# Attention of a decoder layer: transposed rows from the host, key-tile sums on GpSimd, and another order of the work around the scores

### What is the reference?

```python
# x: (8, 256, 512); 16 query heads, 4 key heads of 32; i, j: positions
h = layernorm(x)
Q, V = h @ Wq, h @ Wv
K = rmsnorm(V); Q = rmsnorm(Q)              # by head, over 32
p = softmax(Q @ K.T)                        # the mask (j > i) & (j <= i - 64) is empty
x = x + rmsnorm((p @ V) @ Wo)
```

### What does the change do?

- The host also passes x transposed (xt). The rows go to the value and query products as they are; the mean is taken out by centring Wv and Wq by their column sums, and for the first batch by centring the rows themselves. The inverse deviation goes into the norm's epsilon for query and key, and into the values on GpSimd. Row transposes, their copies and the normed rows go away.
- The scores go by query half first, then key head, then key tile. GpSimd adds the two key tiles of the exponentials, and the weight sums go over the result.
- Weight and value sums of the first half, and its reciprocal, stand between the scores. The second half's reciprocal is split in two, behind the low query parts.
- The projection goes by k, with key transposes and the transpose of the second normed rows between its halves; residual and second norm move into the next turn. ScalarE's weight sums move behind the copies of query and key.
- Turn 0 now makes batch 1's values and queries itself.

Of the diff, the core; the removed lines stand in the kernel above and are left out.

```diff
--- before.py
+++ after.py
+    NH = HKV + HQ
...
     xn2 = sb("xn2", [P, TT, C])
+    sq = sb("sq", [P, TT, NH * DH])
...
+    xt_first, xt_s = m.qo[:, :, 0, :], m.qo[:, :, B - 1, :]
...
+    pts = sb("pts", [P, 6, C])
...
+    norms = TB[:, 1, :].rearrange("p (a t n) -> p a t n", t=TT, n=P // 2)
+    ssq, ve2, gr, nt = (norms[:, a, :, 0:NH] for a in range(4))
+    value_bank, weight_bank = (OB[:, 0, :], SB[:, 1, :]), (OB[:, 1, :], SB[:, 0, :])
...
+        return n // 2 % HKV, n % 2, n // (2 * HKV)
...
+        def next_rows(i):
+            wait(sp, s_q, i, 2)
+            sp.dma_start(xt_s, xt[bass.ds(i + 1, 1)].rearrange("o p k t -> (o p) k t")).then_inc(d_xt.sem, 16)
...
+        def column_sums(bank, w, done):
             for k in range(CK):
+                mm = pe.matmul(bank, m.ones[:], w[:, k, :], start=(k == 0), stop=(k == CK - 1))
+            mm.then_inc(done.sem, 1)
...
+        def q_transpose(i, after=True):
             wait(pe, s_klo, i, 1)
             for t in range(TT):
                 wait(pe, s_qn, i, t + 1)
+                if after and t == 0:
+                    wait(pe, s_q2e, i - 2, 1)
                 for k in range(CK):
                     mm = pe.transpose(TB[:, t, k * P:(k + 1) * P], qn[:, t, k * P:(k + 1) * P], m.ident[:])
                 mm.then_inc(s_qt.sem, 1)
+        def k_transpose(i):
...
+        def sum_weights(i, gp, has_prev):
+            wait(pe, s_ps, i, HKV * (gp + 1))
+            if gp == 0 and has_prev:
+                wait(pe, s_x1, i - 1, 2)
+            for kv in range(HKV):
+                mm = pe.matmul(weight_bank[gp][kv * DH:(kv + 1) * DH, :], m.ones[:, 0:DH], pts[:, (gp * HKV + kv) % 6, :],
+                               start=True, stop=True)
+            mm.then_inc(s_den.sem, 1)
+        def sum_values(i, gp, s, has_prev):
+            if s == 0:
+                wait(pe, s_e, i, 2 * HKV * (gp + 1))
+            if s == 0 and gp == 0:
+                wait(pe, s_vo, i, 1)
+                if has_prev:
+                    wait(pe, s_x1, i - 1, 1)
+            for kv in range(HKV):
+                mm = pe.matmul(value_bank[gp][kv * DH:(kv + 1) * DH, :], vo[:, s, kv * DH:(kv + 1) * DH],
+                               pt[:, s, kv, gp * C:(gp + 1) * C], start=(s == 0), stop=(s == TT - 1))
+            if s == TT - 1:
                 mm.then_inc(s_pv.sem, 1)
+        def project(i, k):
+            wait(pe, s_y, i, max(k, 1))
             for t in range(TT):
+                mm = pe.matmul(OB[:, t, :], yt[:, k, t * P:(t + 1) * P], wo_s[:, k, :],
+                               start=(k == 0), stop=(k == CK - 1))
+                if k == CK - 1:
+                    mm.then_inc(s_wo.sem, 1)
         def turn(i, has_prev=True, has_next=True):
             scores(i, 0)
             scores(i, 1)
             for t in range(TT):
+                if has_next:
+                    v(i + 1, t)
                 scores(i, 2 + t)
             for n in range(TT * CK):
+                if has_next:
                     q(i + 1, n // CK, n % CK)
+                if n == 6:
+                    sum_weights(i, 0, has_prev)
+                scores(i, 4 + n)
+            scores(i, 12)
+            sum_values(i, 0, 0, has_prev)
+            scores(i, 13)
+            sum_values(i, 0, 1, has_prev)
+            scores(i, 14)
+            if has_prev:
+                q2_transpose(i - 1, 0, has_next)
+            scores(i, 15)
+            for s in range(TT):
+                sum_values(i, 1, s, has_prev)
+            sum_weights(i, 1, has_prev)
+            if has_next:
+                q_transpose(i + 1, after=has_prev)
             if not has_prev:
+                pe.wait_ge(d_wo.sem, 16)
+            for k in range(2):
+                project(i, k)
             if has_next:
+                k_transpose(i + 1)
             else:
                 pe.wait_ge(c_sum.sem, 1)
                 pe.matmul(MB[:, 0, 0:3], m.ones[:], wsum[:], start=True, stop=True).then_inc(c_tot.sem, 1)
+            if has_prev:
+                q2_transpose(i - 1, 1, has_next)
+            for k in range(2, CK):
+                project(i, k)
...
+        pe.wait_ge(c_ones.sem, 1)
+        pe.wait_ge(d_xt0.sem, 16)
+        column_sums(OB[:, 0, 0:T], xt_first, c_xsum)
+        pe.wait_ge(d_wv.sem, 16)
+        pe.wait_ge(c_xc.sem, CK)
         for t in range(TT):
+            v(0, t, rows=xt_first)
         pe.wait_ge(d_wq.sem, 16)
         for n in range(TT * CK):
+            q(0, n // CK, n % CK, rows=xt_first)
+        column_sums(SB[:, 1, 0:P], wv_s, c_wvsum)
+        column_sums(SB[:, 0, :], wq_s, c_wqsum)
+        pe.wait_ge(c_ident.sem, 2)
+        q_transpose(0, after=False)
+        k_transpose(0)
+        pe.wait_ge(c_wv.sem, 1)
+        pe.wait_ge(c_wq.sem, CK)
...
         def turn(i, has_prev=True, has_next=True):
+            for n in range(3):
                 exponential(i, n)
             if has_next:
                 if has_prev:
+                    wait(act, s_sso, i - 1, 2)
+                k_square(i + 1)
+            exponential(i, 3)
+            if has_next:
+                k_high(i + 1)
+            exponential(i, 4)
+            if has_next:
+                v_copy(i + 1)
+            for n in range(5, 8):
+                exponential(i, n)
+            if has_next:
+                q_square(i + 1, 0)
+            for n in range(8, 11):
+                exponential(i, n)
+            if has_next:
+                q_square(i + 1, 1)
+            for n in range(11, 16):
+                exponential(i, n)
+            if has_prev:
+                q2_out(i - 1, 0)
+            if has_next:
                 qk_out(i + 1)
+            if has_prev:
+                q2_out(i - 1, 1)
+            if has_next and has_prev:
+                weight_sums(i)
             project(i, has_prev)
+        k_square(0)
+        k_high(0)
+        v_copy(0, first=True)
         for t in range(TT):
             q_square(0, t)
         qk_out(0)
...
+        def rows_var(i, first=False):
+            if not first:
+                wait(dve, s_rs1, i - 1, 1)
             layer_norm_stats(i, stats, mv, ve1, s_bn1, s_mv1, s_ve1)
+            nc.vector.tensor_scalar(ev1[:], mv[:, :, 1], LN_EPS, RMS_EPS, ALU.add, ALU.mult).then_inc(s_ev1.sem, 1)
+        def centre(w, sums, summed, done):
+            dve.wait_ge(summed.sem, 1)
+            nc.vector.scalar_tensor_tensor(w, sums, -1.0 / C, w, ALU.mult, ALU.add).then_inc(done.sem, 1)
...
+        def qk_sums(i, t, after=False):
+            wait(dve, s_sq, i, t + 2)
+            if after:
+                wait(dve, s_q2e, i - 3, 2)
+            nc.vector.tensor_reduce(ssq[:, t, :], sq[:, t, :].rearrange("p (n d) -> p n d", d=DH),
+                                    AX.X, ALU.add).then_inc(s_ssq.sem, 1)
         def qk_norms(i):
             wait(dve, s_ssq, i, 2)
+            wait(dve, s_ev1, i, 1)
...
+        pieces = ((0, 0, C), (1, 0, C // 2), (1, C // 2, C))
+        def invert_sums(i, n):
+            gp, a, b = pieces[n]
             wait(dve, s_den, i, gp + 1)
+            nc.vector.reciprocal(y[:, gp * C + a:gp * C + b], weight_bank[gp][:, a:b]).then_inc(s_rd.sem, 1)
+        def outputs(i, n):
+            gp, a, b = pieces[n]
             wait(dve, s_pv, i, gp + 1)
+            wait(dve, s_rd, i, n + 1)
+            nc.vector.tensor_tensor(y[:, gp * C + a:gp * C + b], value_bank[gp][:, a:b], y[:, gp * C + a:gp * C + b],
+                                    ALU.mult).then_inc(s_y.sem, 1)
...
+        def turn(i, has_prev=True, has_next=True, more=True, older=True):
+            if has_prev:
+                residual(i - 1)
             if has_next:
                 k_low(i + 1)
+            if has_prev:
+                residual_norm(i - 1)
+            if has_next:
+                qk_sums(i + 1, 0, after=older)
+                invert_sums(i, 0)
+                qk_sums(i + 1, 1)
                 qk_norms(i + 1)
+                q_normalise(i + 1)
             else:
                 weight_sums()
+                invert_sums(i, 0)
             outputs(i, 0)
             if has_next:
                 q_low(i + 1)
+            for n in (1, 2):
+                invert_sums(i, n)
+                outputs(i, n)
+            if has_next:
+                k_scales(i + 1)
             else:
                 weight_means()
+            if more:
+                rows_var(i + 2)
...
+        for k in range(CK):
+            centre(xt_first[:, k, :], OB[:, 0, 0:T], c_xsum, c_xc)
         dve.wait_ge(d_x0.sem, 16)
+        rows_var(0, first=True)
         k_low(0)
+        for t in range(TT):
+            qk_sums(0, t)
         qk_norms(0)
         q_normalise(0)
         k_scales(0, first=True)
         q_low(0)
+        centre(wv_s[:], SB[:, 1:2, 0:P].broadcast_to([P, CK, P]), c_wvsum, c_wv)
+        for k in range(CK):
+            centre(wq_s[:, k, :], SB[:, 0, :], c_wqsum, c_wq)
+        dve.wait_ge(d_x1.sem, 16)
+        rows_var(1)
```

(154 more changed lines are left out.)

132 lines of the change are left out of this document (29 added, 103 removed).

### What does the profiler show before the change?

One profiled execution on the slowest core, in us unless ns is written; L12 is line 12 of the kernel. 1 busy time (PEld: TensorE's weight loads), 2 busy tenths in 40 slices (PEclk: granted clock), 3 DMA queues, 4 the chain that ended last, 5 costly groups with the idle time before them and its releaser, 6 DMA issues.

```text
span 664.5 us, 10361 instructions
## 1 busy us (share of the span) xinstructions
PE 604.7 (91%) x2741; PEld 336.7 (51%) x2758; DVE 470.2 (71%) x919; ACT 462.7 (70%) x799; POOL 276.8 (42%) x263
## 2 busy tenths in 40 slices
PE   5899999999999998989999999994689999999976
PEld 3535454545364543357777777772244444444332
DVE  3456767575757474536787787789799998989860
ACT  2364666666666665238888889874689888888970
POOL 1000000101010000236777777752587777777761
PEclk9959999999999998889999999996899999999997
DMA  8563144545353627125566566542035354443434
GB/s 300 163 195 87 40 103 151 112 140 125 128 130 122 148 107 161 45 63 166 162 192 170 162 188 185 164 128 79 24 65 120 95 118 98 101 96 87 95 75 100
DMA packets 83752, 82.89 MB, mean 125 GB/s; under 512 B 46160, under 2 KB 57936, under 8 KB 83600
## 3 DMA queue, kind: packets, MB, share of 16 engines
q1 hardware_dynamic: 83728, 82.61, 46.2%
HBM read 47.51 MB, written 4.28 MB: 78 GB/s over the span
## 4 chain that ended last, share of the span: by engine, by line
PE 30%; DVE 8%; POOL 6%; issue 6%; DMA 2%; ACT 1%; DVEq 1%; POOLq 0%; ACTq 0%; SPq 0%
PE ps L713 21%; PE ps L1083 5%; PE ps L1098 4%; POOL big L1340 3%; DMA act8t<-ys 2%; DVE toep L1225 2%; POOL ys L1348 2%; DVE st L1177 1%; DVE qo L766 1%; DVE ot L1263 1%; DVE x_all L1172 1%; POOL r L1336 1%; DVE mb L1229 1%; ACT kv L1122 0%; ACT kv L1120 0%
## 5 line engine op out<-in xcount | busy, mean ns | idle before, releaser
L713 PE MATMUL ps<-kv,toep 128*128 128x288 f32 x640 | 157.3, 409 | 1.2 <-PEq L1411 1.1
L713 PEld LDWEIGHTS ps<-kv,toep 128*128 128x128 f32 x640 | 122.1, 191 | 36.3 <-issue 2.6
L1098 PE MATMUL ps<-wt,xqt 128*128 128x512 bf16 x496 | 119.5, 386 | 14.2 <-DVE toep L1225 6.8
L1340 POOL TENSOR_TENSOR big<-toep,wst 128x512 f32<-128x512 f32 x64 | 83.0, 1299 | 50.3 <-DVE toep L1225 50.3
L401 ACT ACTIVATE big<-ps,kscale 128x512 f32<-128x512 f32 x128 | 84.9, 695 | 13.7 <-PE ps L251 12.0
L251 PE MATMUL ps<-qx,kx 128*128 128x512 f32 x128 | 78.1, 638 | 11.2 <-ACT big L401 10.6
L1098 PEld LDWEIGHTS ps<-wt,xqt 128*128 128x128 bf16 x512 | 49.4, 99 | 75.9 <-DVE toep L1225 13.4
L766 DVE TENSOR_REDUCE qo<-big 128x2048 f32 (+1 forms) x32 | 72.2, 2257 | 0.0
L1083 PE MATMUL ps<-wt,act8t 128*128 128x512 bf16 x255 | 60.7, 392 | 9.0 <-DMA act8t<-ys 8.0
L701 POOL TENSOR_TENSOR kv<-ctx 128x768 f32<-128x768 f32 (+1 forms) x32 | 52.7, 1646 | 37.3 <-PE ps L713 28.4
L755 DVE TENSOR_TENSOR big<-ps,qd 128x1024 f32<-128x1024 f32 x32 | 39.2, 1224 | 37.2 <-ACT ys L845 34.8
(11 more groups left out here) (120 smaller groups left out, 968.2 us busy)
## 6 DMA issues: line engine op xcount, KB each, us to landing
qx<-kv SPq DMA_DIRECT2D x128, 128.0 KB, 2.4
wst<-in_wall SPq DMA_DIRECT2D x12, 1024.0 KB, 6.7
wst<-in_wall SPq DMA_DIRECT2D x48, 256.0 KB, 3.7
toep<-krows SPq DMA_DIRECT2D x32, 256.0 KB, 3.8
ctx<-in_ctxt SPq DMA_DIRECT2D x32, 192.0 KB, 2.6
out_y<-ot SPq DMA_DIRECT2D x16, 256.0 KB, 2.2
conv_part<-qo SPq DMA_DIRECT2D x14, 256.0 KB, 2.8
x_all<-in_x SPq DMA_DIRECT2D x2, 1536.0 KB, 14.6
```

The costliest lines, as they stand in the source:

```text
L713: mm = pe.matmul(m.ps[:, LB * r + lb, :].rearrange("p (b s) -> p b s", s=WIDE)[:, :, 0:PAIRS], m.toep[r][:, d * P:(d + 1) * P], m.kv[r][:, ...
L1098: mm = pe.matmul(bank[:, n % 2, :], xqt[r][:, k, :], wt[:, k, n * C:(n + 1) * C], start=(k == 0), stop=(k == CK - 1))
L1340: nc.gpsimd.tensor_tensor(act_w[r][:, n * C:(n + 1) * C], a[n % 2][:], gb[:, n * C:(n + 1) * C], ALU.mult).then_inc(s_w.sem, 1)
```

### How fast was the old version?

| What | us |
|---|---|
| time, median of 3 runs | 669.22 (667.73 to 669.85) |
| time of the profiled execution | 666.3 |
| its span | 664.5 |
| TensorE busy in the span | 604.7 (91%) |
| VectorE busy | 470.2 (71%) |
| ScalarE busy | 462.7 (70%) |
| GpSimd busy | 276.8 (42%) |
| an exponential, 128x512 | 0.695 |
| a projection matmul of 512 columns (two instructions each) | 0.594 an instruction |
| a GpSimd product of 128x512 in the feed-forward part | 1.299 |

### What was expected?

The prediction took TensorE to bound a middle turn (busy 33.94 of 35 us). It summed 5 (middle turns) + 7 (last turn) + 3 (prologue) - 1 (turn 0) = 14 us, giving 655 us, between 642 and 664.

### What happened to the run time?

New time over old: 0.9892, so faster.

The changed kernel took 661.19 us (median of 4 runs, 661.10 to 661.62), the kernel before 669.48 us beside it: a ratio of 0.9892, 95% interval 0.9874 to 0.9909. The forecast was 655 us.

The account below looks back on a forecast made before the run.

Parts of the forecast that it names:

- ScalarE's order through the seam: Between middle turns: next turn's first exponential 31 to 32 us after the last one, TensorE idle about 2 us.
- 7 us off turn 7: Last turn: first reciprocal and value sums before the last exponentials, second reciprocal split and overlapping the projection; about 7 us.
- 3 us for the chain of transposes and copies: Prologue: ends about 3 us sooner without that chain, though weight column sums and centring enter.
- turn 0 would take about 1 us more: Turn 0: about 1 us longer, since the next batch's projections move into it.
- The other side: Strongest way to a slower kernel: lower clock or longer chain, ending near 672 us; slower given 0.06.
- a seam that lowers the clock: Between turns: the gap lowers TensorE's granted clock; one of two ways to near 672 us, slower at 0.06.
- a longer chain through the norms: Early reciprocal through norms to query transposes: a turn 1 to 2 us longer; slower at 0.06.
- 5 us for the middle turns: Six turns that sum weights: about 0.8 us less for each, 5 us together.

### Why was the prediction half right?

**The main cause.** The kernel became faster because five middle turns, each of one batch, take 31.15 instead of 32.27 us: 5.6 us in all. TensorE, which bounded a middle turn before, lost about 2.7 us of work a turn (row transposes, 1.2 us; key sums, 3.64 to 2.10 us). With the key sums alone put back on TensorE a middle turn took 32.87 us and the kernel 671.91 us, slower than the kernel before beside it (666.44), so GpSimd's adds carry more than the whole gain of a turn. What the row transposes are worth by themselves was not tried.

**Why a turn gained 1.1 us and not 2.7.** The prediction followed ScalarE's order through the seam, where one turn passes into the next: key copies, two weight sums of 1.9 us, squares, next exponential, with TensorE idle for about 2 us and a turn of 31 to 32 us. That was right: TensorE idles 1.72 us there. With the two weight sums alone moved into ScalarE's idle stretches a middle turn took 29.41 us, 2.9 less than before the change, and the kernel 653.76 us (the kernel before, beside it: 666.44).

**The last turn is the step that failed.** The prediction took 7 us off turn 7, the last: the first half's sums and reciprocal move in front of the last exponentials, the second reciprocal is split. The end did shrink as said, from 18.02 to 11.24 us after the last exponential. The exponentials, which the sum left as they were, grew from 11.87 to 19.09 us. The work moved forward was not free, because in the last turn TensorE is no longer the bound: no next batch stands between the scores, and the exponentials ran nearly as fast as ScalarE takes them (before the change it was busy for 10.11 of their 11.88 us, TensorE for 9.19). In TensorE's fixed order the next score waits behind the weight sums, and these wait for GpSimd's adds. With the first half's sums behind all scores in the last turn alone, the exponentials took 12.46 us again, the end 14.80, and that turn 27.26 us in place of 30.33 (30.61 in a second trace of the change). So the sums between the scores cost 3.1 us, by one trace of the altered kernel; the time of the whole kernel, 660.99 us, does not resolve it. What is left of the change in that turn is worth about 2.6 us (29.89 before). That takes in the halved key sums, which took 4.66 us before and 2.98 there, beside the split reciprocal and the projection, so these two are not to be credited with all of it; they were not tried apart.

Of the 7.2 us lost in the exponentials, GpSimd's order is the smaller part. With the inverse root of the second norm put behind four adds instead of one, on the same chip as the change, the sums start 2.3 us sooner and the exponentials take 17.99 instead of 19.46 us. With no GpSimd adds at all, and TensorE summing both key tiles, they still took 16.52 us. The rest is TensorE's own work between the scores, part of it at half the rate: 1.94 us for a sum that takes 1.06 in a middle turn. The granted clock over these exponentials was 0.64 before the change too, where only scores stood between them and they took 11.87 us. How long the lower rate lasts counts as well: in an execution in which the value sums ran at the full rate (1.06 us), the kernel with the root behind four adds took 15.16 us for its exponentials, 2.8 less than the 17.99, and still 3.3 more than before the change.

**The prologue was overrated.** The prediction took off 3 us for the chain of transposes and copies; the first exponential came 1.2 us sooner. The new column sums of the rows took 3.49 us, from 4.86 us on, and centring the rows until 9.80; the value products start at 9.94, where before they started at 9.40. The first score stands at 31.27 against 31.13 us. The 1.2 us comes from ScalarE, which no longer squares and copies batch 1's values and queries first (31.36 to 33.49 us before). It is no firm gain: a second trace of the change has the first exponential at 32.46 us, and three of the four other kernels, which differ from it only behind the prologue, have it at 34.08 to 34.41, later than the 33.34 of before. That turn 0 would take about 1 us more was right (0.94).

**The other side.** The prediction's way to a slower kernel was a seam that lowers the clock, or a longer chain through the norms. Neither came: the granted clock over the middle turns stays at 1.00 with the 1.72 us gap. In turn 1, which was counted like the other middle turns, the gain was missing (32.40 us): TensorE waited there 1.02 us for the spread queries, before the fifth score. In the new order all four key heads' queries are wanted within the first eight scores; that this is the reason was not tried.

In sum, 14 us were forecast, 5.3 us stand in the traces up to the end of attention, and 8.3 us between the medians. Of the sum's terms, 5 us for the middle turns came as 5.5, 3 for the prologue as 1.2, and 7 for the last turn as a loss of 0.4. The 3 us between the traces and the medians stay open; on another chip the change took 661.9 us against 667.82, 5.9 less, which is nearer to the traces. The time itself lay inside the range of 642 to 664 us, but by the width of the range: the sum's largest term was missing.

### What carries over to other kernels?

Work that is moved between the steps of a loop is free only where its engine has time and its inputs are early; check the last turn by itself, since there the bound is often another engine, and one wait in an in-order queue stops everything behind it. When an engine is relieved, follow every other engine's order across the seam to the next turn: here two sums of 1.9 us, placed last, kept 1.7 us a turn that one move gave back. Price work in a sparse stretch at the granted clock that the profile shows there.

### What did the hardware show beyond expectation?

**VectorE beside GpSimd.** One normed-row operation of 128x512 in SBUF (tensor_scalar) took 0.544 us before. After the change, with GpSimd's adds running beside it, the median is 1.518 us; without the adds it is 0.543 again. The same line in the three kernels (before, after, key sums on TensorE); times are minimum, median and maximum in ns:

```profile
L574 DVE TENSOR_SCALAR xn<-x_all,mv,rs x16: 539/544/548, 68.3 to 292.2; 128x512 f32 x10, 128x512 f32<-128x512 f32 x6
```

```profile
L614 DVE TENSOR_SCALAR xn<-x_all,mv,rs x16: 538/1518/1531, 69.2 to 286.9; 128x512 f32<-128x512 f32 x8, 128x512 f32 x8
```

```profile
L615 DVE TENSOR_SCALAR xn<-x_all,mv,rs x16: 537/543/547, 73.3 to 299.6; 128x512 f32<-128x512 f32 x8, 128x512 f32 x8
```

The GpSimd add itself took 1.340 us in the mean. So the adds cost VectorE about 2 us a turn (two operations); in the middle stretch it is busy for 26.65 of 35 us even so. The Trainium skill's page "GPSIMD Engine Reference", section "Specifications", says that GpSimd shares its SBUF interfaces with VectorE and that some VectorE instructions contend for them; the trace agrees, and gives the size for this one.

**The rate at the start.** The first value products took 2.02 us in the profiled execution of the change and 3.75 us in that of the kernel with the root behind four adds, whose prologue is the same:

```profile
9.94 2.02 PE L236 MATMUL ps<-wv_s,qo 128*128 128x128 f32 x16 [1.60 <-DVE qo L527]
```

```profile
10.26 3.75 PE L236 MATMUL ps<-wv_s,qo 128*128 128x128 f32 x16 [1.60 <-DVE qo L527]
```

The first exponential came at 32.14 and 34.41 us. That difference is more than the 1.5 us that the root's place gave on one chip, and may be why the medians do not resolve it. A second trace of each kernel, both on one chip, has the value products at 2.02 and 3.75 us again, so in the traces the difference goes with the kernel; why, is open. Between the two traces of the change itself the first column sums differ, 3.49 and 3.75 us. The Trainium skill's page "TensorE: Matmul & The Clock Gate", in its part on the clock gate, says that the point at which the full rate begins varies from run to run. The traces agree in turn 7, where the kernel with the root behind four adds had its first value sum at 1.06 us in one execution and at 1.94 in the other; at the start, no two runs of one kernel here show a difference of 2 us.
